# An order of its own for each engine's jobs, in place of equal steps of one tile

## The chip, the cores and the metric

The kernel runs on one core of one Trainium2 chip. The metric is device microseconds of one execution, lower is better. Engines are named as in the profile: PE (TensorE, the matrix engine), DVE (VectorE), ACT (ScalarE), POOL (GpSimd), SP (SyncE, which here only starts DMAs). Each engine works its own queue strictly in the order written; semaphores tie them together.

## What is computed

The input is 64 sequences of 64 features and 256 times. Windows of 8 times are pooled to 32 positions with softmax weights; then come one attention layer (16 query heads, one key and value head, rotary positions, normed queries and keys, causal mask) and one mixture of 8 experts of which each token takes 2.

```python
def reference(x, L0_tok_w, L0_tok_b, ...):
    h = _L0_tok_ref(x, L0_tok_w, L0_tok_b)              # windows of 8: softmax of scores, weighted sum
    h = h + _L0_attn_ref(_layernorm(h, axis=-1), ...)   # q, k: rope, rmsnorm; masked softmax; out @ wo.T
    h = h + _L0_ffn_ref(_layernorm(h, axis=-1), ...)    # softmax router, top 2 of 8, gelu experts
    return h
```

## The kernel before

**Tiles and quarters.** The 64 sequences are cut into four quarters (q = 0 to 3) of 16, each into four tiles of four sequences, so there are 16 tiles (n = 0 to 15). A tile's softmax block is 128 rows by 512 columns. All arithmetic is float32, with some products as two-part float32r.

**Stages.** The pooling works in two halves of the input, each with four products `pool_sum(half, i)`; `window_sum` does the additions of some on POOL. Per quarter: `ln1`, transpose `xT`, query products `A` (four jobs), key and value product `kv`, rotation of keys on POOL (`rope`), key norm (`keys`, which also does the first layer norm of the next quarter), rotation of queries on PE (`D`, four jobs), sums of squares `ss`, transpose `ssT`, `query_scales`. Per tile: score product `S`, `by_query` (a DVE transpose out of PSUM, then the row maximum), `scale` on POOL (subtract the maximum, multiply by the query scale), `exp_out` on ACT, `sums` on DVE, `normalise` on POOL, `by_key` (a second DVE transpose), `PV` on PE, `attended_out` (a copy on ACT). Per quarter again: output product `OP`, `y_out`, `yT`, `ln2` (residual and second layer norm), `x2T`, `xs2_hi` and `xs2_lo`, router product `lg`, `router`, `gate_exp`, `top2` (20 small DVE operations), transpose `cT`, first expert product `L1`, `gelu`, gate broadcast `cb`, `gate_hidden`, second expert product `L2`, `zT`, `finish`, and a store from SP's queue.

**Order.** Each engine's program is a hand-written loop over the quarters (PE lines 142 to 207, POOL 503 to 525, ACT 713 to 770, DVE 1081 to 1129): one step per tile, in which fixed pieces of quarter r = q+1 (queries and keys), f = q-1 (output, second norm, router) and g = q-2 (experts) are laid between the softmax jobs of tiles n to n+3. The loop's last pieces follow it, and for the last quarters stand after the loop.

**PSUM.** Five regions: P0, P1, P2 of two banks and B4, B5 of one. `pe_order` gives each PE job a region. In the loop all score jobs `S` use P0, all other large jobs alternate between P1 and P2, the small ones between B4 and B5. A job waits until its region's previous user has been emptied, and its reader waits until it is filled:

```python
def claim(*key):
    r = region_of[key]
    if use_of[key] > 1:
        pe.wait_ge(freed[r], use_of[key] - 1)
    return ps[r]
```

`link` lets an engine wait for its own previous instruction (lines 412 and 786). Copies on ACT all have line 545, so the trace tells them apart by their tiles.

## Time and profile before

| | us |
|---|---|
| three timed runs | 248.94, 251.3, 252.79 (median 251.3) |
| the profiled execution, as timed | 248.79 |
| its span in the trace | 247.0 |

| engine | busy us | share of the span | instructions |
|---|---|---|---|
| PE | 190.6 | 77% | 1746 |
| DVE | 167.4 | 68% | 411 |
| ACT | 120.0 | 49% | 174 |
| POOL | 81.9 | 33% | 94 |

The mean granted clock of TensorE is 0.896 of full speed. DMA is done after about 37 us apart from the stores. PE's busy time includes 62 filler matmuls on zeros (lines L1160, 17.7 us). The busy shares are means over stages with different limits, so the times are read by stretch.

### The profile page before, as it was taken

The page shows a single profiled execution, that of the slowest core. Times are in us where ns is not written, and L with a number is a line of the kernel's source. Part 1 is how long each engine was busy: PE and PEld are TensorE (multiplying, and loading weights), DVE is VectorE, ACT ScalarE, POOL GpSimd, SP SyncE. Part 2 cuts the span into 40 slices and gives each one's busy share as a digit, 9 for nine tenths or more (in the row PEclk, how much of TensorE's full clock was granted, in tenths as well). Part 3 has the DMA queues.
Part 4 walks back from the last instruction along what each step waited for, and adds up shares of the span by engine and source line. Part 5 has one row for each costly group of instructions (what it writes and reads, how often), then busy time and mean ns, then how long its engine had stood idle before and what let it go on. Part 6 is the DMA issues. An engine that isn't in the chain of part 4 may idle for free.

```text
span 247.0 us, 4540 instructions
## 1 busy us (share of the span) xinstructions
PE 190.6 (77%) x1746; PEld 123.1 (50%) x1746; DVE 167.4 (68%) x411; ACT 120.0 (49%) x174; POOL 81.9 (33%) x94
## 2 busy tenths in 40 slices
PE   8699987942989919889993999899398178593764
PEld 4256556932667603647940565696154134271622
DVE  1068797988769683698987549898574948408451
ACT  2002278532598634289746618974744122810450
POOL 1003267014877533554333045551313333100000
PEclk9999999996799995999997699999889756997578
DMA  5699930000000000000000000000000000000000
GB/s 161 198 263 343 335 75 4 0 3 0 0 1 3 0 3 1 3 0 4 0 3 0 3 0 0 24 3 3 0 3 0 21 0 3 0 0 1 24 0 21
DMA packets 7317, 9.28 MB, mean 38 GB/s; under 512 B 1920, under 2 KB 6656, under 8 KB 7168
## 3 DMA queue, kind: packets, MB, share of 16 engines
q1 hardware_dynamic: 6464, 7.81, 10.6%
q10 hardware_dynamic: 832, 1.19, 1.7%
q8 instruction: 14, 0.23, 0.4%
q14 instruction: 7, 0.06, 0.1%
HBM read 8.47 MB, written 0.52 MB: 36 GB/s over the span
## 4 chain that ended last, share of the span: by engine, by line
PE 59%; DVE 16%; issue 10%; ACT 9%; DMA 4%; SPq 1%; DVEq 0%; ACTq 0%
PE ps_P L1264 12%; PE ps_P L1295 7%; PE ps_P L1307 6%; PE ps_P L1228 4%; DMA x_sb<-x 4%; ACT q_sb L545 3%; PE ps_B L1375 3%; PE ps_B L1247 3%; PE ps_P L1284 3%; PE ps_B L1160 3%; PE ps_P L1360 2%; PE ps_B L1332 2%; PE ps_B L1173 2%; PE ps_B L1316 2%; ACT x_sb L677 2%
## 5 line engine op out<-in xcount | busy, mean ns | idle before, releaser
L545 ACT ACTIVATE q_sb<-ps_P 128x1024 f32<-128x1024 f32 x32 | 32.5, 1027 | 27.8 <-PE ps_P L1295 24.5
L1295 PE MATMUL ps_P<-probT,x_sb 64*128 64x512 f32 x64 | 22.5, 783 | 22.6 <-issue 22.2
L432 POOL TENSOR_TENSOR sq_sb<-sq_sb,row_stat 128x512 f32<-128x512 f32 x16 | 16.8, 1052 | 61.9 <-DVE row_stat L986 61.9
L1264 PE MATMUL ps_P<-q_sb,rot_sb 128*128 128x128 f32 x256 | 31.0, 278 | 3.1 <-ACT q_sb L545 3.1
L1264 PEld LDWEIGHTS ps_P<-q_sb,rot_sb 128*128 128x128 f32 x256 | 29.3, 192 | 5.4 <-issue 5.4
L422 POOL TENSOR_TENSOR sq_sb<-sq_sb,row_stat 128x512 f32<-128x512 f32 x16 | 16.8, 1049 | 27.7 <-DVE row_stat L980 27.7
L1228 PE MATMUL ps_P<-xs,wqT 128*128 128x512 f32 x64 | 18.7, 426 | 1.2 <-DVE xs L927 0.6
L545 ACT ACTIVATE qr_sb<-ps_P 128x1024 f32<-128x1024 f32 x16 | 16.4, 1022 | 5.5 <-PE ps_P L1264 5.3
L1295 PEld LDWEIGHTS ps_P<-probT,x_sb 64*128 64x128 f32 x64 | 5.9, 215 | 25.9 <-issue 25.1
L985 DVE TENSOR_REDUCE row_stat<-sq_sb 128x16 f32<-128x512 f32 x16 | 10.9, 682 | 11.2 <-ACT sq_sb L632 11.1
L425 POOL TENSOR_TENSOR sq_sb<-sq_sb,rq 128x512 f32<-128x512 f32 x16 | 17.0, 1060 | 3.2 <-DVE rq L809 2.0
L1059 DVE TENSOR_TENSOR x_sb<-ps_P,x_sb 128x1024 f32<-128x1024 f32 x8 | 9.6, 1224 | 11.3 <-PE ps_P L1360 11.3
L1307 PE MATMUL ps_P<-q_sb,woT 64*64 64x256 f32 x256 | 16.0, 403 | 0.2 <-ACT q_sb L545 0.2
L545 ACT ACTIVATE xs<-ps_B 128x512 fp32r<-128x512 f32 x8 | 6.6, 823 | 17.8 <-PE ps_B L1324 9.3
L1228 PEld LDWEIGHTS ps_P<-xs,wqT 128*128 128x128 f32 x64 | 11.7, 198 | 6.0 <-issue 2.3
L1160 PE MATMUL ps_B<-zeros 128*64 128x256 f32 x42 | 12.7, 458 | 1.7 <-POOL zeros L487 1.2
L1307 PEld LDWEIGHTS ps_P<-q_sb,woT 64*64 64x64 f32 x256 | 10.3, 144 | 6.4 <-issue 1.9
L545 ACT ACTIVATE x_sb<-ps_B 128x256 f32<-128x256 f32 (+1 forms) x12 | 5.5, 454 | 16.4 <-PE ps_B L1375 10.3
L872 DVE TENSOR_TENSOR prod<-ps_P,x_sb 128x1024 f32<-128x1024 f32 x8 | 9.8, 1222 | 3.8 <-PE ps_P L1184 3.7
L994 DVE STREAM_TRANSPOSE probT<-sq_sb 128x512 f32<-128x512 f32 x16 | 11.2, 702 | 1.2 <-POOL sq_sb L432 1.2
L977 DVE STREAM_TRANSPOSE sq_sb<-ps_P 128x512 f32<-128x512 f32 x16 | 11.1, 695 | 0.8 <-PE ps_P L1284 0.8
L1284 PE MATMUL ps_P<-qr_sb,x_sb 64*32 64x256 f32 x256 | 11.6, 435 | 0.0
(154 smaller groups left out, 378.1 us busy)
## 6 DMA issues: line engine op xcount, KB each, us to landing
x_sb<-x SPq DMA_DIRECT2D x4, 512.0 KB, 7.8
x_sb<-x SPq DMA_DIRECT2D x2, 1024.0 KB, 10.7
rot_sb<-rot SPq DMA_DIRECT2D x1, 2048.0 KB, 13.6
cst<-const ACTq DMA_DIRECT2D x1, 565.0 KB, 4.0
qr_sb<-wq_t ACTq DMA_DIRECT2D x2, 256.0 KB, 6.7
woT<-wo_t SPq DMA_DIRECT2D x2, 256.0 KB, 12.0
out<-prod SPq DMA_DIRECT2D x4, 128.0 KB, 1.9
qr_sb<-w_t SPq DMA_DIRECT2D x2, 128.0 KB, 12.5
```

Of the source, the lines that this page charges most:

```text
L422: link(nc.gpsimd.tensor_tensor(r, r, row_stat[:, n % PROB_RING, 0, :].unsqueeze(2).to_broadcast([P, H, W]), ALU.subtract))
L425: nc.gpsimd.tensor_tensor(r, r, rq[:, n, :].unsqueeze(2).to_broadcast([P, H, W]), ALU.mult).then_inc(S["logits_ready"], 1)
L432: nc.gpsimd.tensor_tensor(r, r, row_stat[:, n % PROB_RING, 2, :].unsqueeze(2).to_broadcast([P, H, W]), ALU.mult).then_inc(S["prob_ready"], 1)
L545: return nc.scalar.activation(o, i, ACT.Copy)
L977: nc.vector.transpose(prob[:, n % PROB_RING, :, :].rearrange("p (g a) s -> p g (a s)", g=2), t[:, :].rearrange("p (g n) -> p g n", g=2)[:, ...
L994: nc.vector.transpose(probT[:, n % 2, :], flat_rows(n)).then_inc(S["prob_moved"], 1)
L1160: mm(o[0:64, 0:256], zeros[:, 0:64], zeros[:, :], start=True, stop=True)
L1228: ins = mm(o[:, 512 * a:512 * a + 512], wqT[:, part, P * p:P * p + P], xs[:, q % 2, :], start=part == 0, stop=part == 1)
L1264: i = mm(o[:, P * t:P * t + P], rot_sb[:, 8 * k + t, :], q_sb[:, q % 2, 8 * k + t, :, :].rearrange("p a b -> p (a b)"), start=True, stop=True)
L1284: i = mm(o[W * j4:W * j4 + W, 512 * h2:512 * h2 + 256], keys_sb[r, b, :], qr_sb[r, b, :, :].rearrange("p a t -> p (a t)"), start=False, st ...
L1295: i = mm(o[:, 512 * s:512 * s + 512], values_sb[r, q % 2, T, :], probT[r, n % 2, :], start=True, stop=True)
L1307: i = mm(o[64 * h2:64 * h2 + 64, 512 * bb:512 * bb + 256], woT[r, h, :], o_sb[r, q % 2, h, :], start=a == 0, stop=a == NPAIR - 1)
```

## The change

The loops of all four engines are replaced by written-out lists: every job of every engine has its own place, and the lists don't follow one step per tile any more. In `pe_order` each job has a region of its own choice, so that scores, query products, rotations, PV and expert products use P0, P1 and P2 in turn. Work of the next quarter, of the second pooling half and of the experts stands earlier or later than before. Four jobs are split in two: `scale` into `less_max` and `scale`, `by_query` into `by_query` and `row_max`, `ln2` into `y_add` and `ln2`, `top2` into `first_choice` and `second_choice`. Three semaphores are added. The job bodies stay as they were, but for the splits. The lists below are cut; DVE's is whole.

```diff
--- before.py
+++ after.py
 def pe_order():
 
-    jobs = []
...
+    p0, p1, p2, b4, b5 = "P0", "P1", "P2", "B4", "B5"
+    return [
+        (("score", 0), b4), (("wb", 0, 0), p1), (("wb", 0, 1), p2), (("hT", 0), b4), (("wb", 0, 2), p2),
+        (("score", 1), b5), (("wb", 0, 3), p0), (("xT", 0), b4), (("A", 0, 0), p1), (("A", 0, 1), p2), (("hT", 1), b4),
+        (("A", 0, 2), p0), (("kv", 0), b5), (("A", 0, 3), p1), (("wb", 1, 0), p2), (("D", 0, 0), p1), (("D", 0, 1), p0),
+        (("D", 0, 2), p2), (("ss", 0), b5), (("xT", 1), b4), (("wb", 1, 1), p1), (("wb", 1, 2), p0), (("KT", 0), b5),
+        (("ssT", 0), b4), (("A", 1, 0), p2), (("D", 0, 3), p1), (("kv", 1), b5), (("wb", 1, 3), p2), (("S", 0), p0),
+        (("A", 1, 1), p1), (("S", 1), p2), (("hT", 2), b4), (("S", 2), p1), (("A", 1, 2), p0), (("A", 1, 3), p2),
+        (("S", 3), p1), (("D", 1, 0), p0), (("D", 1, 1), p2), (("D", 1, 2), p0), (("KT", 1), b5), (("D", 1, 3), p1),
+        (("ss", 1), b4), (("S", 4), p2), (("PV", 0), p0), (("ssT", 1), b5), (("PV", 1), p2), (("S", 5), p1),
+        (("PV", 2), p0), (("PV", 3), p2), (("xT", 2), b4), (("hT", 3), b5), (("OP", 0), p2), (("A", 2, 0), p1),
+        (("yT", 0), b4), (("A", 2, 1), p2), (("kv", 2), b4), (("A", 2, 2), p1), (("S", 6), p0), (("A", 2, 3), p2),
+        (("x2T", 0), b4), (("S", 7), p1), (("D", 2, 0), p2), (("lg", 0), b4), (("D", 2, 1), p1), (("D", 2, 2), p2),
+        (("PV", 4), p1), (("D", 2, 3), p0), (("KT", 2), b4), (("L1", 0, 0), p2), (("L1", 0, 1), p0), (("S", 8), p1),
+        (("ss", 2), b4), (("PV", 5), p2), (("ssT", 2), b4), (("S", 9), p0), (("cT", 0), b5), (("PV", 6), p2),
+        (("PV", 7), p1), (("xT", 3), b4), (("S", 10), p2), (("OP", 1), p1), (("A", 3, 0), p0), (("cb", 0, 0), p2),
+        (("yT", 1), b5), (("cb", 0, 1), p1), (("A", 3, 1), p0), (("A", 3, 2), p2), (("kv", 3), b4), (("S", 11), p1),
+        (("A", 3, 3), p0), (("L2", 0), b5), (("x2T", 1), b4), (("PV", 8), p0), (("D", 3, 0), p2), (("lg", 1), b5),
+        (("D", 3, 1), p0), (("D", 3, 2), p1), (("PV", 9), p2), (("D", 3, 3), p0), (("KT", 3), b4), (("ss", 3), b5),
+        (("S", 12), p1), (("S", 13), p2), (("PV", 10), p1), (("ssT", 3), b4), (("PV", 11), p0), (("zT", 0), b4),
+        (("S", 14), p1), (("OP", 2), p2), (("S", 15), p0), (("yT", 2), b5), (("L1", 1, 0), p1), (("cT", 1), b4),
+        (("L1", 1, 1), p0), (("cb", 1, 0), p2), (("cb", 1, 1), p1), (("x2T", 2), b4), (("PV", 12), p0), (("L2", 1), b5),
+        (("PV", 13), p1), (("PV", 14), p2), (("PV", 15), p1), (("lg", 2), b5), (("OP", 3), p1), (("yT", 3), b4),
+        (("cT", 2), b4), (("L1", 2, 0), p1), (("cb", 2, 0), p2), (("x2T", 3), b5), (("L1", 2, 1), p0), (("zT", 1), b4),
+        (("lg", 3), b5), (("cb", 2, 1), p1), (("L2", 2), b4), (("L1", 3, 0), p2), (("zT", 2), b5), (("L1", 3, 1), p0),
+        (("cT", 3), b4), (("cb", 3, 0), p1), (("cb", 3, 1), p2), (("L2", 3), b5), (("zT", 3), b4),
+    ]
...
-            def scale(n):
+            def less_max(n):
 
                 pool.wait_ge(S["row_max"], n + 1)
                 r = tile_rows(n)
-                link(nc.gpsimd.tensor_tensor(r, r, row_stat[:, n % PROB_RING, 0, :].unsqueeze(2).to_broadcast([P, H, W]),
-                                             ALU.subtract))
+                nc.gpsimd.tensor_tensor(r, r, row_stat[:, n % PROB_RING, 0, :].unsqueeze(2).to_broadcast([P, H, W]),
+                                        ALU.subtract).then_inc(S["less_max"], 1)
+
+            def scale(n):
+
+                pool.wait_ge(S["less_max"], n + 1)
                 pool.wait_ge(S["scales"], n // NT + 1)
...
             pool.wait_ge(S["pool_w_ready"], 1)
...
+            wq_lo()
             window_sum(0, 2)
...
+            small_lo()
+            expert_weights()
             squares(0, 0)
-            rope(0)
             squares(0, 2)
             squares(0, 4)
+            rope(0)
             squares(0, 6)
...
+            window_sum(1, 1)
+            rope(1)
+            less_max(0)
+            less_max(1)
+            scale(0)
+            scale(1)
...
@block.scalar
...
+            exp_out(3)
+            attended_out(0)
+            attended_out(1)
+            attended_out(2)
+            attended_out(3)
+            xs_hi(2)
+            exp_out(4)
+            y_out(0)
+            xs_by_batch(2)
+            q_out(2, 0)
+            exp_out(5)
...
+            attended_out(15)
+            gate_exp(2)
             y_out(3)
+            gateT_out(2)
+            gelu(2, 0)
+            xs2_hi(3)
+            gelu(2, 1)
+            gate_exp(3)
             z_out(2)
-            xs2_hi(3)
-            gate_exp(3)
             gelu(3, 0)
+            gateT_out(3)
             gelu(3, 1)
-            gateT_out(3)
             z_out(3)
...
+            def row_max(n):
+
                 wait_freed(dve, "S", n)
                 red(row_stat[:, n % PROB_RING, 0, :], tile_rows(n), AX, ALU.max).then_inc(S["row_max"], 1)
...
-            def ln2(s):
+            def y_add(s):
...
                 tt(h2, t[:, 0:256], h, ALU.add).then_inc(is_freed("yT", s), 1)
+
+            def ln2(s):
+
                 wait_freed(dve, "yT", s)
...
-            def top2(s):
...
+            def first_choice(s):
...
+                largest(p_, m1, e1, o1)
+                stt(out=p2, in0=o1, scalar=-4.0, in1=p_, op0=ALU.mult, op1=ALU.add).then_inc(S["first_chosen"], 1)
+
+            def second_choice(s):
...
+                dve.wait_ge(S["first_chosen"], s + 1)
                 largest(p2, m2, e2, o2)
...
             ln1(0)
+            key_gains()
             pool_sum(0, 2)
             xs_lo(0)
             pool_sum(0, 3)
             pool_softmax_begin(1)
...
+            pool_softmax_end(1)
             mask_operands()
+            pool_sum(1, 0)
+            ln1(1)
             keys(0)
...
+            xs_lo(1)
+            pool_sum(1, 1)
+            pool_sum(1, 2)
+            query_scales(0)
+            pool_sum(1, 3)
+            by_query(0)
+            row_max(0)
+            by_query(1)
+            row_max(1)
+            by_query(2)
+            keys(1)
+            row_max(2)
+            by_query(3)
+            sums(0)
+            row_max(3)
+            sums(1)
+            sums(2)
+            by_key(0)
+            expert_selectors()
+            by_key(1)
+            by_query(4)
+            sums(3)
+            by_key(2)
+            by_key(3)
+            row_max(4)
+            by_query(5)
+            query_scales(1)
+            row_max(5)
+            xs_lo(2)
+            sums(4)
+            y_add(0)
+            ln2(0)
+            by_key(4)
+            sums(5)
+            by_query(6)
+            by_query(7)
+            row_max(6)
+            xs2_lo(0)
+            by_key(5)
+            row_max(7)
+            router(0)
+            keys(2)
+            first_choice(0)
+            second_choice(0)
+            sums(6)
+            sums(7)
+            by_query(8)
+            by_key(6)
+            row_max(8)
+            by_key(7)
+            query_scales(2)
+            by_query(9)
+            row_max(9)
+            xs_lo(3)
+            by_query(10)
+            row_max(10)
+            sums(8)
+            gate_hidden(0, 0)
+            y_add(1)
+            gate_hidden(0, 1)
+            ln2(1)
+            by_key(8)
+            by_query(11)
+            sums(9)
+            row_max(11)
+            xs2_lo(1)
+            by_key(9)
+            sums(10)
+            router(1)
+            keys(3)
+            first_choice(1)
+            second_choice(1)
+            sums(11)
+            by_key(10)
+            by_query(12)
+            row_max(12)
+            by_key(11)
+            by_query(13)
+            query_scales(3)
+            row_max(13)
+            by_query(14)
+            sums(12)
+            row_max(14)
+            finish(0)
+            by_key(12)
+            y_add(2)
+            by_query(15)
+            ln2(2)
+            row_max(15)
+            gate_hidden(1, 0)
+            sums(13)
+            sums(14)
+            gate_hidden(1, 1)
+            by_key(13)
+            sums(15)
+            by_key(14)
+            by_key(15)
+            xs2_lo(2)
+            router(2)
+            first_choice(2)
+            second_choice(2)
+            y_add(3)
+            ln2(3)
+            xs2_lo(3)
             gate_hidden(2, 0)
+            router(3)
+            finish(1)
             gate_hidden(2, 1)
...
+            first_choice(3)
+            second_choice(3)
             finish(2)
...
             gate_hidden(3, 0)
             gate_hidden(3, 1)
             finish(3)
```

## Rows read from the trace of the kernel before

**Rows 1.** Stretches A-D, tail: length; busy us of PE, PEld, DVE, ACT, POOL; granted clock.
```profile
51.30:91.00 39.70, 27.04 (x293) 20.11 (x293) 31.45 (x63) 22.99 (x33) 24.08 (x26) 0.91 0.01 1
91.00:131.70 40.70, 34.28 (x369) 23.00 (x369) 31.90 (x88) 25.46 (x38) 15.79 (x17) 0.92 0.01 2
131.70:174.80 43.10, 37.61 (x391) 24.62 (x391) 32.79 (x86) 28.27 (x42) 16.05 (x17) 0.92 0.01 5
174.80:212.20 37.40, 24.56 (x210) 12.65 (x210) 24.69 (x64) 13.62 (x20) 12.63 (x12) 0.77 0.01 4
212.20:247.00 34.80, 23.10 (x154) 14.36 (x154) 15.04 (x46) 10.97 (x17) 0.00 (x0) 0.80 0.02 8
```


**Rows 2.** DVE's waits in A: for whom, us in total, times, longest.
```profile
DVE row_stat L985 <- ACT sq_sb L632: 4.0, 3, 2.8
DVE prod L872 <- PE ps_P L1184: 2.8, 2, 2.0
```

**Rows 3.** DVE's waits in B.
```profile
DVE row_stat L985 <- ACT sq_sb L632: 3.7, 1, 3.7
DVE prod L1003 <- PE ps_B L1316: 2.2, 1, 2.2
DVE xs L1016 <- ACT xs L545: 0.6, 1, 0.6
```

**Rows 4.** DVE's two largest waits in C.
```profile
DVE x_sb L1059 <- PE ps_P L1360: 3.3, 2, 2.2
DVE prod L1003 <- PE ps_B L1316: 3.0, 1, 3.0
```

**Rows 5.** DVE's four largest waits in D.
```profile
DVE x_sb L1059 <- PE ps_P L1360: 3.7, 2, 3.2
DVE row_stat L985 <- ACT sq_sb L632: 3.1, 1, 3.1
DVE prod L1003 <- PE ps_B L1316: 2.9, 1, 2.9
DVE probT L994 <- POOL sq_sb L432: 1.2, 1, 1.2
```

**Rows 6.** Timeline of PE: start, duration, instruction, idle time before and releaser.
```profile
93.15 2.08 PE L1295 MATMUL ps_P<-probT,x_sb 64*128 64x512 f32 x4 [5.08 <-issue]
```

**Rows 7.** Timeline of DVE: start of `query_scales(1)`, transpose of tile 4, `by_key(3)`.
```profile
88.01 0.16 DVE L965 TENSOR_SCALAR x_sb<-ps_B 128x64 f32<-128x64 f32 x1
91.00 0.71 DVE L977 STREAM_TRANSPOSE sq_sb<-ps_P 128x512 f32<-128x512 f32 x1
92.34 0.70 DVE L994 STREAM_TRANSPOSE probT<-sq_sb 128x512 f32<-128x512 f32 x1
```

**Rows 8.** Groups of DVE: product, reduction, `xs_lo`; busy us, mean ns, idle before.
```profile
L872 DVE TENSOR_TENSOR prod<-ps_P,x_sb 128x1024 f32<-128x1024 f32 x8 | 9.8, 1222 | 3.8 <-PE ps_P L1184 3.7
L879 DVE TENSOR_REDUCE pooledT<-prod 128x128 f32<-128x1024 f32 x5 | 6.1, 1221 | 0.2
L927 DVE TENSOR_TENSOR xs<-ps_B,xs 64x512 fp32r<-64x512 f32 x4 | 4.2, 1042 | 1.6 <-ACT xs L545 1.6
```

**Rows 9.** DVE's waits from 31.7 us to tile 0's transpose.
```profile
DVE stat L940 <- POOL key_tmp L456: 1.4, 1, 1.4
DVE sq_sb L977 <- PE ps_P L1284: 0.8, 1, 0.8
```

**Rows 10.** Timeline of DVE: first operation of `top2(0)`, and the one after it.
```profile
123.02 0.14 DVE L1033 TENSOR_REDUCE r<-rt 128x4 f32<-128x32 f32 x1
127.83 0.68 DVE L985 TENSOR_REDUCE row_stat<-sq_sb 128x16 f32<-128x512 f32 x1
```

**Rows 11.** Timeline of DVE and POOL: one operation beside a POOL product, and alone.
```profile
165.64 1.06 DVE L1037 TENSOR_TENSOR rt<-rt,r 128x32 f32<-128x32 f32 x1
167.86 0.19 DVE L1037 TENSOR_TENSOR rt<-rt,r 128x32 f32<-128x32 f32 x1
165.60 1.05 POOL L425 TENSOR_TENSOR sq_sb<-sq_sb,rq 128x512 f32<-128x512 f32 x1
```

More of the change, by code:

```diff
@@ new lines, in _ @@
+            less_max(6)
+            less_max(7)
+            scale(6)
+            scale(7)
+            normalise(6)
+            normalise(7)
+            less_max(8)
+            scale(8)
+            gate_zeros()
+            less_max(9)
+            scale(9)
+            less_max(10)
+            normalise(8)
+            scale(10)
+            rope(3)
+            normalise(9)
+            less_max(11)
+            scale(11)
+            normalise(10)
+            normalise(11)
+            less_max(12)
@@ L528, in _ @@
+            scale(12)
+            less_max(13)
+            scale(13)
+            normalise(12)
+            less_max(14)
+            scale(14)
+            less_max(15)
+            scale(15)
+            normalise(13)
+            normalise(14)
+            normalise(15)
         @block.scalar
@@ new lines, in _ @@
+            q_out(2, 3)
+            xs2_hi(0)
+            q_square(2, 1)
+            q_square(2, 2)
+            q_square(2, 3)
+            q_square(2, 4)
+            qr_out(2, 0)
+            q_square(2, 5)
+            qr_out(2, 1)
+            exp_out(6)
+            exp_out(7)
+            gate_exp(0)
+            q_square(2, 6)
+            q_square(2, 7)
+            qr_out(2, 2)
+            qr_out(2, 3)
+            attended_out(4)
+            keys_in(2)
+            gelu(0, 0)
+            gelu(0, 1)
@@ new lines, in _ @@
+            ssq_out(2)
+            attended_out(5)
+            attended_out(6)
+            attended_out(7)
+            xs_hi(3)
+            exp_out(8)
+            gateT_out(0)
+            y_out(1)
+            q_out(3, 0)
+            xs_by_batch(3)
+            q_out(3, 1)
+            q_square(3, 0)
+            q_square(3, 1)
+            exp_out(9)
+            kv_out(3)
+            q_out(3, 2)
+            q_out(3, 3)
+            exp_out(10)
+            z_out(0)
+            xs2_hi(1)
```

384 lines of the change are left out of this document (114 added, 270 removed).

## The prediction

> **What bounds the kernel now.** I read the trace in this order: the table of stretches, then what VectorE waited for in each, then TensorE around one of its long gaps. I cut the run where VectorE begins tiles 4, 8 and 12, because the kernel before issues one equal step per tile [rows 1]. A is 51.3 to 91.0 us (from tile 0's transpose to tile 4's), B to 131.7 (tile 8), C to 174.8 (tile 12), D to 212.2 (the last `by_key`), and the tail runs to 247.0. The reader is to see two things. No engine is full: VectorE works 31.5 of 39.7 us in A, 31.9 of 40.7 in B, 32.8 of 43.1 in C. And the fullest engine changes: VectorE in A and D, both in B, TensorE in C (37.6 of 43.1 us).
>
> Where the rest goes is in the waits. VectorE stands 6.8 us in A, 6.5 in B, at least 6.3 in C and 10.9 in D, each time for one of four things: the exponentials, a product behind the second layer norm, the combine broadcast, a pooling product [rows 2 to 5]. TensorE stands 5.08 us before the PV of tile 3 [rows 6]. The page calls that "issue", but the queue of VectorE explains it: `query_scales(1)` and the transpose and maximum of tile 4 stand ahead of `by_key(3)`, which starts at 92.34 us and lasts 0.70, and PV starts at 93.15 [rows 6, 7]. So a job that could run waits behind jobs of another tile, and then TensorE waits too. In D and the tail the granted clock is 0.77 and 0.80 [rows 1]: such gaps also cost speed of the matmuls behind them. The kernel is bound by order, not by one engine's work.
>
> **What the change does to the work.** No arithmetic is added or removed. The four splits cost next to nothing: `less_max`/`scale`, `by_query`/`row_max`, `y_add`/`ln2` and `first_choice`/`second_choice` part where the kernel already waits for its own previous instruction, so one wait replaces another; I take 0, and at most some hundredths of a microsecond for each of 40 joints. Filler matmuls stay. The table loads of ScalarE, counted along its two orders from Exp to Gelu and back, stay eight. The stores on SP's queue follow `zT(0)` to `zT(3)` in the same sequence. On GpSimd, `expert_weights` moves ahead of the first squares and `rope(1)` and a pooling sum ahead of the first softmax job. All of that lies under VectorE's longer start; without that cover it would push tile 0 by these jobs' own length.
>
> **F, up to tile 0.** VectorE now finishes the second pooling half before tile 0: four products and two reductions of 1.22 us, `xs_lo(1)` of 1.04, and `query_scales(0)`. The last is priced by `query_scales(1)`: 88.01 to 91.00, so 3.0 us [rows 7, 8]. That is 7.3 + 1.0 + 3.0 = 11.3 us more, less the two waits of 1.4 and 0.8 us before tile 0, which have work now [rows 9]: 51.3 + 11.3 - 2.2 = 60.4 us. Tile 0 starts nine microseconds later.
>
> **A.** What moved to F leaves A, and `query_scales(1)` goes to B: 39.7 - 6.8 (waits) - 11.3 - 3.0 = 18.6 us of dense VectorE work, so tile 4 can start at 79.0 instead of 91.0.
>
> **B.** Four tiles, a layer norm, keys, scales and a choice, as before: 40.7 - 6.5 = 34.2 us dense, to 113.2. (`sums(3)`, `by_key(2)`, `by_key(6)` and `finish(0)` change sides at the cuts; in the whole sum they cancel.)
>
> **C.** VectorE has 43.1 - 6.3 = 36.8 us, TensorE 37.6 us of matmuls. TensorE gains one set of square sums and loses two first expert products, about even, so it is the fuller: 37.6 us, to 150.8.
>
> **D.** `query_scales(3)` comes in (3.0) and the choice of quarter 2 goes to the tail (123.02 to 127.83 in quarter 0: 4.8 us [rows 10]): 37.4 - 10.9 + 3.0 - 4.8 = 24.7 us, to 175.5.
>
> **Waits that stay.** Below, 0. Above, all of before: 6.8 + 6.5 + 6.3 + 10.9 = 30.5 us. I take 8, a quarter. It is not 0, since one chain still has nothing beside it: `by_key(3)`, PV(3), four copies `attended_out(0..3)` in a row on ScalarE, OP(0), `y_out(0)`, a query product, yT(0), `y_add(0)`; behind the four copies `xs_hi(2)` and `exp_out(4)` must stand, and `sums(4)` on VectorE waits for that. It is nearer 0 than 30.5, since the jobs behind each of the four waits of before now have another tile's job ahead of them: `y_add(1)` stands between two `gate_hidden`, `keys(2)` before `first_choice(0)`, `by_key(2)` and `by_key(3)` before the maximum of tile 4.
>
> **Tail.** From the last `by_key` the chain is the old one: PV, copy, OP, yT, layer norm 3, router, choice 3, broadcast, second expert product, store; 34.8 us [rows 1]. Gained: the last copy no longer stands behind four Gelus, and L2(2) is no longer ahead of yT(3). Lost: choice 2 is now done here (4.8 us, under the copy, OP and yT of the last quarter; without this cover it is all added), and a Gelu with its table load stands before `gate_exp(3)`. I set it at 34.8, between about 32 and 40.
>
> **Sum.** 175.5 + 8 + 34.8 = 218.3 us of span. The profiled execution took 248.79 us with a span of 247.0, so 1.8 us lie around it: 220.1. That is 28.7 below 248.79; the median before is 251.3, so 222.6, which I round to **222**.
>
> **A rule against it.** One choice operation of 128x32 took 1.06 us at 165.64 and 0.19 us at 167.86; in the first case a GpSimd product ran from 165.60 to 166.65, and the operation ended with it [rows 11]. The Trainium skill, "SBUF — State Buffer", section "SBUF: two separate sides", has the rule behind it: VectorE instructions with two SBUF inputs and GpSimd instructions exclude each other for a whole instruction. This row agrees. By that rule the two engines are not as independent as my sum, which adds VectorE's work as it ran beside GpSimd before.
>
> **Rivals.** *VectorE stretched by GpSimd.* GpSimd works 15.8 us of B's 40.7, but the same work will fill a shorter stretch. The kernel has sixteen chains of small VectorE operations (four each of layer norm, keys, scales, choice). If each meets one more GpSimd product, that is 16 x (1.06 - 0.19) = 14 us: 236 us. For it: row 165.64. Against it: such a loss was already in the chains that I priced, and many meet none. Chance 0.11.
>
> *The waits come back elsewhere.* Scores had P0 nearly to themselves; now all three large regions hold scores, query products, rotations, PV and expert products in turn, so a score job can wait until ScalarE or VectorE has emptied a foreign tile. If the waits are as long as before, the sum is 175.5 + 30.5 + 34.8 + 1.8 = 242.6, or 245 on the median. Only the moved pooling work then pays. For it: an engine's queue is still in order, and one late job blocks everything behind. Chance 0.15, half of it within 2% of before.
>
> *Slower: the late start is not won back.* Tile 0 comes at 60.4 instead of 51.3, and every quarter takes as long as before although its load is less, since the chain from score to PV (two transposes, maximum, three GpSimd products, exponential, sums) sets its pace: 60.4 + 39.7 + 40.7 + 43.1 + 37.4 + 34.8 + 1.8 = 257.9, or 260 on the median. It decides when A to D together need more than 151.8 us, against 160.9 before and 123.1 in my forecast. Against it: A loses 14.3 us of VectorE's own work outright. Chance 0.08.
>
> **Chances and range.** My forecast has 0.66 and by itself spans 211 (no waits, a tail 2 us shorter) to 232. To 240 the range takes in the stretched VectorE and half of the returning waits: 0.63 + 0.10 + 0.07 = 0.80. A measurement of this kernel tells about 2% from no change, 246.3 to 256.3 us. Faster: 0.66 + 0.11 + 0.08 = 0.85; within it 0.07; slower 0.08.
>
> **What would show it.** In the profile after: tile 0's transpose near 60 us, tile 4's near 79 to 82, tile 8's near 113 to 120, tile 12's near 151 to 158, the last `by_key` near 184; VectorE's waits for the exponentials and for yT below 2 us each; no gap of 5 us before a PV; a tail of 33 to 37 us. It is wrong in F if tile 0 is later than 64, wrong in the waits if C takes over 42 us, and wrong in the tail if the choice of quarter 2 ends after yT(3) has been ready for more than 2 us.

## The result and the profile after

Four runs of the changed kernel took 203.84 to 209.14 us, with a median of 207.31 us against 251.3 before: a ratio of 0.818, 95% interval 0.803 to 0.834. The ratio is formed of the two faster runs (203.84 and 206.22), since the other two lie over 1.5% above the fastest, and so it is lower than the quotient of the medians, 0.825. The forecast of 222 us had the direction and the mechanism right, but the gain is 44 us and not 29, and 207.3 lies below the forecast range of 211 to 240. The profiled execution took 209.14 us with a span of 207.3 us, so again 1.8 us lie around the span. The term by term comparison below uses this execution, which is the longest of the four.

First the table of stretches of the kernel after, cut at the same places as [rows 1]: tile 0's transpose, tile 4, tile 8, tile 12, the last `by_key`, the end. Columns: start and end, length, then busy us and number of instructions of PE, PEld, DVE, ACT, POOL, then TensorE's granted clock, the DMA share and GB/s.

```profile
63.30:79.80 16.50, 15.84 (x242) 12.32 (x242) 15.80 (x35) 12.81 (x20) 11.85 (x13) 1.00 0.01 2
79.80:115.80 36.00, 32.87 (x353) 23.79 (x355) 31.57 (x90) 26.64 (x39) 19.64 (x22) 0.95 0.01 2
115.80:150.50 34.70, 34.41 (x441) 24.71 (x429) 30.03 (x86) 28.04 (x42) 18.61 (x20) 1.00 0.01 2
150.50:174.00 23.50, 19.35 (x194) 9.61 (x183) 20.59 (x50) 13.29 (x18) 12.96 (x13) 1.00 0.02 6
174.00:207.30 33.30, 23.98 (x176) 15.48 (x176) 19.90 (x70) 14.30 (x21) 0.00 (x0) 0.95 0.04 13
```

Stretches A to D have shrunk from 160.9 to 110.7 us, and F has grown from 51.3 to 63.3 us. The engines are also full now where they weren't: in A VectorE and TensorE both work 15.8 of 16.5 us, and in C TensorE works 34.41 of 34.70 us. The lengths don't hang on this one execution: a later run of the same kernel, profiled at 204.63 us with a span of 202.8, has 62.0 us for F, 16.5, 36.0, 33.0 and 23.5 for A to D and 31.7 for the tail.

Next, what VectorE waits for in A to D together. Columns: for whom, us in all, times, longest.

```profile
DVE probT L1005 <- POOL sq_sb L337: 1.8, 3, 0.6
DVE xs L935 <- ACT xs L490: 1.4, 1, 1.4
DVE row_stat L996 <- ACT sq_sb L577: 1.3, 3, 0.7
DVE x_sb L1080 <- PE ps_P L1436: 1.1, 1, 1.1
DVE prod L1014 <- PE ps_B L1392: 1.0, 1, 1.0
```

These five are all, and they add up to 6.6 us, against the 30.5 us that stood in [rows 2 to 5] and 32.8 us with the smaller waits that those rows leave out. The exponentials (row_stat) fell from 4.0 us in A alone and 3.7 us in B alone to 1.3 us in all. Two lines of the timeline follow: PE's PV of tile 3, whose gap of 5.08 us in [rows 6] was the forecast's main witness, and VectorE's addition behind yT(3) in the tail, which begins the last second layer norm. Behind them stands the page's line of busy times.

```profile
83.82 1.13 PE L1371 MATMUL ps_P<-probT,x_sb 64*128 64x512 f32 x4 [0.17 <-issue]
182.01 0.42 DVE L1014 TENSOR_TENSOR prod<-ps_B,h_sb 128x256 f32<-128x256 f32 x1 [0.76 <-PE ps_B L1392]
```

```profile
PE 179.5 (87%) x1746; PEld 121.5 (59%) x1746; DVE 158.7 (77%) x411; ACT 118.9 (57%) x174; POOL 82.0 (40%) x94
```

The gap before PV(3) is 0.17 us now. The last line holds something that I hadn't forecast: VectorE has the same 411 instructions as before but 158.7 us of work, where it had 167.4.

### The profile page after: what moved, and what is told of

Same layout as the page of the kernel before. It is cut to its first block, busy times and chain, and to the rows that moved or that the text cites. A ratio compares the mean times of both kernels' runs of the same rounds, so it can differ in the third digit from the quotient of the medians.

```text
span 207.3 us, 4535 instructions
## 1 busy us (share of the span) xinstructions
PE 179.5 (87%) x1746; PEld 121.5 (59%) x1746; DVE 158.7 (77%) x411; ACT 118.9 (57%) x174; POOL 82.0 (40%) x94
## 4 chain that ended last, share of the span: by engine, by line
PE 44%; DVE 27%; issue 10%; ACT 8%; POOL 4%; DMA 4%; SPq 1%; DVEq 0%; POOLq 0%; ACTq 0%
PE ps_P L1340 8%; PE ps_P L1383 7%; PE ps_P L1371 5%; DMA x_sb<-x 4%; PE ps_P L1304 4%; DVE x_sb L1080 4%; PE ps_B L1249 3%; PE ps_B L1236 3%; PE ps_B L1451 3%; ACT q_sb L490 2%; DVE row_stat L996 2%; POOL sq_sb L330 2%; DVE probT L1005 2%; DVE sq_sb L985 2%; PE ps_B L1392 1%
## 5 line engine op out<-in xcount | busy, mean ns | idle before, releaser
L1340 PEld LDWEIGHTS ps_P<-q_sb,rot_sb 128*128 128x128 f32 x256 | 32.6, 209 | 5.4 <-issue 5.4
L1340 PE MATMUL ps_P<-q_sb,rot_sb 128*128 128x128 f32 x256 | 34.3, 297 | 1.5 <-ACT q_sb L490 1.5
L322 POOL TENSOR_TENSOR sq_sb<-sq_sb,row_stat 128x512 f32<-128x512 f32 x16 | 16.8, 1048 | 12.5 <-DVE row_stat L991 12.5
L1304 PE MATMUL ps_P<-xs,wqT 128*128 128x512 f32 x64 | 19.4, 436 | 1.8 <-DVE xs L935 1.8
L1371 PE MATMUL ps_P<-probT,x_sb 64*128 64x512 f32 x64 | 17.7, 635 | 1.1 <-DVE sq_sb L985 0.6
L1383 PE MATMUL ps_P<-q_sb,woT 64*64 64x256 f32 x256 | 14.7, 379 | 0.4 <-ACT q_sb L490 0.2
L577 ACT ACTIVATE sq_sb<-sq_sb 128x512 f32<-128x512 f32 x16 | 10.0, 629 | 7.7 <-POOL sq_sb L330 7.7
L1236 PE MATMUL ps_B<-zeros 128*64 128x256 f32 x42 | 11.6, 426 | 1.2 <-POOL zeros L392 1.2
L1249 PE MATMUL ps_B<-x_sb,wz 128*32 128x256 f32 x64 | 9.2, 440 | 3.6 <-DMA x_sb<-x 2.8
L1451 PE MATMUL ps_B<-x_sb,w_sb 128*64 128x256 f32 x64 | 9.7, 443 | 2.1 <-DVE x_sb L1080 2.1
L364 POOL TENSOR_TENSOR wqT<-qr_sb,wqT 128x1024 fp32r<-128x1024 f32 x1 | 2.4, 2363 | 21.6 <-ACT wqT L490 21.6
## 6 DMA issues: line engine op xcount, KB each, us to landing
x_sb<-x SPq DMA_DIRECT2D x2, 1024.0 KB, 11.7
```

Of the source, the lines that this page charges most:

```text
L322: nc.gpsimd.tensor_tensor(r, r, row_stat[:, n % PROB_RING, 0, :].unsqueeze(2).to_broadcast([P, H, W]), ALU.subtract).then_inc(S["less_max" ...
L1236: mm(o[0:64, 0:256], zeros[:, 0:64], zeros[:, :], start=True, stop=True)
L1249: i = mm(o[r:r + 32, 0:TIME], wz[:, 30 - 2 * k:62 - 2 * k], x_sb[:, NJ * hf + j, :], start=k == 0, stop=k == 7)
L1304: ins = mm(o[:, 512 * a:512 * a + 512], wqT[:, part, P * p:P * p + P], xs[:, q % 2, :], start=part == 0, stop=part == 1)
L1340: i = mm(o[:, P * t:P * t + P], rot_sb[:, 8 * k + t, :], q_sb[:, q % 2, 8 * k + t, :, :].rearrange("p a b -> p (a b)"), start=True, stop=True)
L1371: i = mm(o[:, 512 * s:512 * s + 512], values_sb[r, q % 2, T, :], probT[r, n % 2, :], start=True, stop=True)
```

## Experiments

### Is the gap before PV really the queue of VectorE?

My theory is that TensorE's "issue" gap of 5 us in the kernel before is another engine's queue: `by_key(3)` stands behind `query_scales(1)`. So in the kernel before I moved two jobs ahead of it, and changed nothing else. The rival was that PV waits for something else, and the move brings nothing.

```diff
-                by_query(n)
                 if q == 0:
+                    by_query(n)
                     query_scales(0)
                     pool_sum(1, 0)
-                else:
-                    by_key(n - 1)
...
                 if r < Q:
+                    by_query(n + 4)
+                    by_key(n + 3)
                     query_scales(r)
```

> The kernel before, one edit at each quarter's end on VectorE: the next tile's by_query and this tile's by_key go ahead of query_scales. Theory 1 (TensorE's gaps of 4 to 5 us before PV come from VectorE's queue): each of three gaps loses most of the 3.0 us of query_scales, 241 to 245 us, and PV's longest wait falls from 5.1 to about 2 us. Theory 2 (VectorE is stretched by the GpSimd product that sums releases): the first operation of query_scales takes 0.2 to 0.4 instead of 1.05 us in these three quarters. Rival (the chain through the scales is what sets the pace, and it now starts later): no faster than 249 us.

Measured: 242.7 us (242.27 to 242.98) against 251.44 us for the kernel before, ratio 0.969 [0.963, 0.975]. First the matmuls of all PVs, in the kernel before and in this run (count, busy us and mean ns, idle time before them and what ended it); then the timeline: PV of tile 3, two instructions of VectorE and the product of POOL that both overlap.

```profile
L1295 PE MATMUL ps_P<-probT,x_sb 64*128 64x512 f32 x64 | 22.5, 783 | 22.6 <-issue 22.2 <-ACT q_sb L545 0.4
L1295 PE MATMUL ps_P<-probT,x_sb 64*128 64x512 f32 x64 | 24.1, 836 | 14.1 <-issue 10.3 <-ACT x_sb L677 3.6 <-ACT q_sb L545 0.3
```

```profile
90.86 2.08 PE L1295 MATMUL ps_P<-probT,x_sb 64*128 64x512 f32 x4 [2.03 <-issue]
90.06 0.70 DVE L994 STREAM_TRANSPOSE probT<-sq_sb 128x512 f32<-128x512 f32 x1
90.91 0.41 DVE L801 TENSOR_SCALAR rq<-x_sb 128x64 int32<-128x64 int32 x1
90.22 1.05 POOL L422 TENSOR_TENSOR sq_sb<-sq_sb,row_stat 128x512 f32<-128x512 f32 x1 [0.24 <-DVE row_stat L980]
```

The gap before PV(3) fell from 5.08 us to 2.03, and the idle time before all PVs from 22.6 us to 14.1; of what is left, 3.6 us stand behind ScalarE's Gelu (x_sb L677). So the reading of [rows 6, 7] is shown: a two-place move in one engine's order, repeated in three quarters, pays 6 to 9 us of the 44. Up to 2 us of it can be VectorE's own work, which fell from 167.4 to 165.5 us. The last two lines matter too, and the section on the hardware comes back to them.

### Which part of the change pays: order, regions, splits

Three runs undo parts. The first takes the new order with the old loop's rule for PSUM regions (scores in P0, other large jobs alternating between P1 and P2, small ones between B5 and B4).

```diff
-    return [
+    listed = [
...
+    big, small, out = [0], [0], []
+    for key, region in listed:
+        if key[0] == "S":
+            region = p0
+        elif region in (p0, p1, p2):
+            region = (p1, p2)[big[0] % 2]
+            big[0] += 1
+        else:
+            region = (b5, b4)[small[0] % 2]
+            small[0] += 1
+        out.append((key, region))
+    return out
```

> The changed kernel with its job order, but PSUM regions by the rule of before: all scores in P0, the other large jobs alternating between P1 and P2, the small ones between B5 and B4. Theory 1 (the gain is VectorE's queue order: dense work plus few waits): regions matter little, 207 to 213 us. Rival (the gain needs the free placement, because scores must not queue for one region): over 220 us, with score jobs waiting for P0.

Measured: 215.93 us (215.56 to 219.11), ratio 0.864 [0.858, 0.871]. VectorE's two largest waits in its stretches A to D, and its stretches B and C:

```profile
DVE sq_sb L997 <- PE ps_P L1372: 4.7, 5, 1.9
DVE probT L1017 <- PE ps_P L1383: 3.0, 2, 1.9
```

```profile
80.60:118.80 38.20, 31.91 (x314) 21.37 (x314) 31.38 (x90) 26.09 (x38) 19.65 (x23) 0.96 0.01 1
118.80:158.15 39.35, 36.73 (x479) 25.36 (x474) 31.69 (x87) 28.66 (x43) 18.87 (x20) 1.00 0.01 2
```

The first wait is that of five transposes for scores that come late; the scores have only P0 here, which the run doesn't separate from other reasons for coming late. The second is a `by_key` whose target was still read by a late PV. Neither is among the waits of the kernel after. B is 2.2 us longer and C 4.7 us, in an execution that took 219.11 us, the longest of the four and 3 us above the others; where in it these 3 us lie isn't known. The times themselves are clear: by the medians 7 to 9 us above the runs of the kernel after. My forecast credited the regions with nothing, so this is a miss.

The second run has the new order and regions and undoes the splits: each pair of half jobs stands together again, at the place of the later or the earlier half.

```diff
             less_max(6)
-            less_max(7)
             scale(6)
+            less_max(7)
             scale(7)
...
             by_query(6)
-            by_query(7)
             row_max(6)
+            by_query(7)
+            row_max(7)
             xs2_lo(0)
             by_key(5)
-            row_max(7)
             router(0)
...
             gate_hidden(0, 0)
-            y_add(1)
             gate_hidden(0, 1)
+            y_add(1)
             ln2(1)
```

> The changed kernel with its order, but the split jobs put together again: less_max stands directly before scale, row_max directly behind by_query, y_add directly before ln2 (the two choices already stand together). Theory 1: the splits are not where the gain comes from, 206 to 211 us. Rival (the early subtraction of the maximum shortens the chain from score to PV, which sets the pace): over 215 us, with VectorE's waits for exponentials back.

Measured: 215.23 us (211.53 to 215.61). The runs spread too far for an interval; by the median and by the fastest run alike it is 8 us above the kernel after (207.31 and 203.84), and 5.5 to 8.5 us above the later runs of that kernel (206.73 and 208.42, fastest 204.63 and 205.98). This too is a miss, as I had priced the splits at nothing. POOL's three products of a tile (subtract the maximum, scale, normalise) show what moved, first in the kernel after, then with the splits undone. Columns: count, then busy us and mean ns, then idle time before them and what ended it.

```profile
L322 POOL TENSOR_TENSOR sq_sb<-sq_sb,row_stat 128x512 f32<-128x512 f32 x16 | 16.8, 1048 | 12.5 <-DVE row_stat L991 12.5
L330 POOL TENSOR_TENSOR sq_sb<-sq_sb,rq 128x512 f32<-128x512 f32 x16 | 17.6, 1104 | 6.7 <-DVE rq L817 6.2
L337 POOL TENSOR_TENSOR sq_sb<-sq_sb,row_stat 128x512 f32<-128x512 f32 x16 | 16.7, 1048 | 18.7 <-DVE row_stat L997 18.7
```

```profile
L322 POOL TENSOR_TENSOR sq_sb<-sq_sb,row_stat 128x512 f32<-128x512 f32 x16 | 17.0, 1060 | 0.9 <-DVE row_stat L991 0.8
L330 POOL TENSOR_TENSOR sq_sb<-sq_sb,rq 128x512 f32<-128x512 f32 x16 | 17.0, 1060 | 9.1 <-DVE rq L817 8.0
L337 POOL TENSOR_TENSOR sq_sb<-sq_sb,row_stat 128x512 f32<-128x512 f32 x16 | 16.7, 1048 | 35.0 <-DVE row_stat L997 35.0
```

The idle time before the three is 37.9 us after and 45.0 us with the splits undone, 7.1 us more, and it moves to `normalise`, on which `by_key` and PV wait. Idle time of GpSimd is no loss in itself; what it costs is read from VectorE. Its largest new wait in A to D is that of two `by_key` for a late PV, and all its waits there add up to 9.6 us instead of 6.6. Its work is 3.6 us longer (162.3 instead of 158.7), with the same 411 instructions. The page's line of busy times follows that wait.

```profile
DVE probT L1005 <- PE ps_P L1371: 2.0, 2, 1.4
```

```profile
PE 181.1 (85%) x1746; PEld 122.5 (57%) x1746; DVE 162.3 (76%) x411; ACT 118.7 (56%) x174; POOL 81.7 (38%) x94
```

So a split gives a place in the order that the undivided job can't have.

The third run undoes both at once, so only the order is new (its edit is the two diffs above together).

> The changed kernel's order with both other parts undone: PSUM regions by the rule of before and the split jobs together again. If regions and splits pay for different waits their losses add: 207 + 9 + 7 = 223 us (220 to 226). If they pay for the same waits: 216 to 218 us.

Measured: 218.35 us (218.23 to 221.81), ratio 0.873 [0.865, 0.882]; the kernel after, run again beside it for the comparison, took 208.42 us (205.98 to 209.04), ratio 0.832 [0.825, 0.839], and the kernel before 249.22.

> The changed kernel unaltered, on the same chip, for comparison: 204 to 209 us.

So in this one comparison the order alone takes off 30.9 us, and regions and splits together 9.9 more. Taken away alone, each cost about 8 of these 10, so what they save overlaps, and one without the other brings only 2 to 3 us (215.93 and 215.23 against 218.35). VectorE's rows agree: its waits in A to D add up to 6.6 us in the kernel after, 14.3 without the regions (in the long execution), 9.6 without the splits and 11.7 without both, and its work to 158.7, 159.0, 162.3 and 162.8 us. The losses of work stay side by side, those of waiting don't add. The regions on the old order, without anything else, have no time: with the large regions taken in turn that order locks itself up, with engines waiting for each other for ever.

### The start or the quarters?

Two runs cross the old and the new order at one point. The first has the new order up to tile 3 (with the second pooling half before tile 0), and the old order and regions from there.

```diff
             by_key(1)
-            by_query(4)
-            sums(3)
             by_key(2)
-            by_key(3)
-            row_max(4)
-            by_query(5)
+            sums(3)
             query_scales(1)
-            row_max(5)
+            by_query(4)
+            row_max(4)
+            by_key(3)
...
```

> New order on all engines up to tile 3 with the second pooling half before tile 0, and behind it the old order, one equal step per tile. Theory 1 (each stretch's gain is its own): the traces put tile 4 at 79.8 instead of 91.0 us, so about 240 us (237 to 243). Rival (the late start is not won back, as quarters take their step time whatever their load): 250 us or more.

Measured: 246.12 us (245.55 to 246.67), ratio 0.986 [0.980, 0.992]. Its stretches:

```profile
61.38:85.44 24.06, 16.42 (x243) 12.45 (x243) 21.72 (x47) 14.36 (x22) 17.56 (x19) 0.89 0.01 2
85.44:128.42 42.98, 36.71 (x383) 24.05 (x383) 32.02 (x89) 28.91 (x42) 16.47 (x18) 0.94 0.01 2
128.42:170.86 42.44, 36.98 (x391) 24.45 (x391) 32.71 (x86) 28.23 (x42) 16.03 (x17) 0.92 0.01 5
170.86:209.50 38.64, 26.22 (x210) 13.62 (x210) 24.68 (x64) 13.31 (x19) 12.62 (x12) 0.73 0.01 4
209.50:244.10 34.60, 23.23 (x154) 13.54 (x154) 15.03 (x46) 11.28 (x18) 0.00 (x0) 0.80 0.03 9
```

Tile 4 comes at 85.4 us instead of 91.0, and the old quarters then keep their pace: 43.0, 42.4 and 38.6 us where [rows 1] has 40.7, 43.1 and 37.4. The new start by itself wins 3 us (2 to 5 by the interval), where I expected about 9. The second run is the mirror image: old order and regions up to tile 3, then the new one.

```diff
-            pool_sum(1, 0)
-            ln1(1)
             keys(0)
-            xs_lo(1)
-            pool_sum(1, 1)
-            pool_sum(1, 2)
-            query_scales(0)
-            pool_sum(1, 3)
+            ln1(1)
+            pool_softmax_end(1)
             by_query(0)
             row_max(0)
+            query_scales(0)
+            pool_sum(1, 0)
...
```

> The old order on all engines up to tile 3, with the old PSUM regions, and behind it the new order of the changed kernel. Theory 1: from tile 4 on the traces give 127.5 instead of 156.0 us, so about 223 us (219 to 228). Rival (the new quarters are only fast because the new start lets work run ahead): 235 us or more.

Measured: 219.12 us (218.55 to 220.05), ratio 0.879 [0.872, 0.886]. Its stretches from tile 4 on:

```profile
91.73:126.87 35.14, 30.79 (x316) 22.98 (x320) 27.63 (x78) 22.77 (x34) 14.91 (x16) 0.87 0.01 2
126.87:161.53 34.66, 34.35 (x439) 24.69 (x429) 29.99 (x86) 28.05 (x42) 16.89 (x19) 1.00 0.01 2
161.53:185.10 23.57, 20.61 (x194) 10.64 (x183) 20.66 (x50) 13.32 (x19) 13.01 (x13) 0.93 0.02 6
185.10:216.80 31.70, 22.52 (x176) 14.56 (x176) 19.80 (x70) 14.28 (x21) 0.00 (x0) 1.00 0.04 14
```

The new quarters take 35.1, 34.7 and 23.6 us here, as in the kernel after (36.0, 34.7, 23.5). So the new quarters win 30 us behind the old start; the new start wins 12 more once the new quarters follow it, but 3 with the old ones. The "slower" rival said that the old chain keeps its pace although its load is less. These runs don't show that: B to D of the first run keep their pace with the load that they had before (VectorE's 32.0, 32.7 and 24.7 us against 31.9, 32.8 and 24.7), and in A, in the new order and with VectorE's load down from 31.5 to 21.7 us, the length fell from 39.7 to 24.1.

### Which engine sets the pace now?

My sum for A, B and D was VectorE's work. If VectorE alone set the pace, more work on it would cost its whole length, and more work elsewhere little. Three runs add work to one engine each; the kernel after, run again beside them, took 206.73 us (204.63 to 208.22), ratio 0.821 [0.813, 0.830]. Its expectation:

> The changed kernel unaltered, beside the padded ones on the same chip: 204 to 209 us. Theory: VectorE is dense from tile 0 to the last by_key (about 111 us), and waits there add up to 5 to 8 us.

VectorE first: each tile's sum over the exponentials is done twice.

```diff
+                link(red(row_stat[:, n % PROB_RING, 1, :], tile_rows(n), AX, ALU.add))
```

> The changed kernel with the sum of each tile done twice on VectorE: 16 more reductions of about 0.7 us, 11.5 us in all, the output unchanged. If VectorE sets the pace in all stretches: 10 to 12 us more than the unaltered kernel. If TensorE or the chain of each tile sets it: at most 4 us more.

Measured: 216.13 us (214.62 to 216.74), ratio 0.861 [0.854, 0.868]. VectorE's busy time grew by 9.4 us (159.1 to 168.5), and the time by 9.4 us: all of it.

TensorE next: three filler matmuls on zeros ahead of each score, into the score's own region.

```diff
+                for _ in range(3):
+                    mm(o[0:64, 0:256], zeros[:, 0:64], zeros[:, :], start=True, stop=True)
```

> The changed kernel with three filler matmuls on zeros ahead of each score job, some 0.3 us each, about 15 us in all. If VectorE alone sets the pace: at most 3 us more. If both are full in the stretches where TensorE's busy time is nearly the stretch (tiles 0 to 4 and 8 to 12): 7 to 9 us more. If TensorE sets it everywhere: 13 us or more.

Measured: 221.86 us (220.12 to 222.66), ratio 0.884 [0.876, 0.891]. The fillers as a group, and the wait of VectorE in A to D that has grown most:

```profile
L1352 PE MATMUL ps_P<-zeros 128*64 128x256 f32 x96 | 24.1, 387 | 0.3 <-ACT x_sb L490 0.3
```

```profile
DVE sq_sb L985 <- PE ps_P L1362: 7.2, 7, 1.9
```

Each filler stands as two records in the trace. They lasted 24.1 us, where I had estimated 15, and cost 15.1 us, 63% of that. VectorE now waits for scores, 7.2 us in seven places, where the kernel after has no such wait.

GpSimd last: one more addition of 1.05 us ahead of each `normalise`, on a spare tile.

```diff
+                z = zeros[:, :].unsqueeze(1).to_broadcast([P, 2, 256])
+                link(nc.gpsimd.tensor_tensor(spare[:, :].rearrange("p (a b) -> p a b", a=2), z, z, ALU.add))
```

> The changed kernel with one more GpSimd addition of 128x512 (about 1.05 us, from zeros to a spare buffer) ahead of each tile's normalise, 17 us in all. If GpSimd has slack and its products don't stretch VectorE: at most 3 us more. If each meets a chain of small VectorE operations and blocks it: 10 to 17 us more, and VectorE's busy time grows by as much.

Measured: 219.25 us (218.27 to 220.09), ratio 0.873 [0.865, 0.881]. The page's busy times and VectorE's largest wait in A to D:

```profile
PE 182.7 (84%) x1746; PEld 121.3 (56%) x1746; DVE 163.4 (75%) x411; ACT 119.4 (55%) x174; POOL 98.4 (45%) x110
```

```profile
DVE probT L1008 <- POOL sq_sb L340: 9.5, 9, 2.1
```

GpSimd has 16.0 us more (82.4 to 98.4), and 12.5 us of it arrive at the end, 78%, although GpSimd is busy for only 45% of the span. VectorE waits 9.5 us for `normalise` instead of 1.8.

So the theory that VectorE alone sets the pace falls. A tile's chain goes through TensorE, VectorE, GpSimd and ScalarE in turn, and on each of the three engines that I loaded, 63 to 100% of the added work is paid. That fits a kernel close to balance. It fits as well a chain that is itself the limit, since each pad stands on that chain; a pad beside it was not tried, nor one on ScalarE. Which part of GpSimd's 12.5 us is its place in the chain and which is VectorE being held up (VectorE's own busy time rose by 4.3 us) this run can't separate.

### A version that might beat both

The start has a stretch at a lower granted clock (0.84 from 33 to 44 us), and in the tail L2(2) stands ahead of L1(3). This run adds nine fillers to the first (the expectation says eight) and turns round the second.

```diff
-... ("wb", 0, 3): 1, ("A", 0, 0): 1,
+... ("wb", 0, 3): 1, ("A", 0, 0): 5, ("A", 0, 2): 2, ("wb", 1, 0): 3,
...
-        (("lg", 3), b5), (("cb", 2, 1), p1), (("L2", 2), b4), (("L1", 3, 0), p2), (("zT", 2), b5), (("L1", 3, 1), p0),
+        (("lg", 3), b5), (("cb", 2, 1), p1), (("L1", 3, 0), p2), (("L1", 3, 1), p0), (("L2", 2), b4), (("zT", 2), b5),
```

> The changed kernel with two edits: eight more filler matmuls in TensorE's gaps between 32 and 44 us, so that the first rotations don't run at the lower clock (7.2 us there against 5.6 in the kernel before), and the first expert products of the last quarter ahead of the second of quarter 2, so that the last Gelus start earlier. If both gaps are on the path: 1 to 2 us less than the changed kernel, 204 to 206. If VectorE covers the start and the last Gelu is not late: no change, 207.

Measured: 207.68 us (204.95 to 208.17), ratio 0.826 [0.820, 0.832], against 206.73 us in the runs of the unaltered kernel (0.821 [0.813, 0.830]): no difference that these runs can tell. The stretch from 33 to 44 us, in that later run of the kernel after and then with more fillers:

```profile
33.00:44.00 11.00, 7.77 (x32) 5.46 (x32) 9.51 (x16) 7.71 (x12) 8.20 (x12) 0.84 0.08 22
```

```profile
33.00:44.00 11.00, 10.65 (x52) 6.85 (x51) 10.12 (x15) 7.36 (x11) 7.78 (x11) 1.00 0.08 22
```

The granted clock went to 1.00, which is the level of 2.4 GHz throughout, and tile 0 came at 62.01 us instead of 61.97. VectorE is at work for 9.5 of these 11 us, so a faster TensorE had little to shorten here. What the second edit does by itself isn't shown.

## Why the prediction was right in kind and wrong in size

The forecast's terms for the span, beside what the profiled execution shows:

| term | forecast us | measured us | difference |
|---|---|---|---|
| F, to tile 0 | 60.4 | 63.3 | +2.9 |
| A | 18.6 | 16.5 | |
| B | 34.2 | 36.0 | |
| C | 37.6 | 34.7 | |
| D | 24.7 | 23.5 | |
| waits that stay | 8 | in A to D (6.6) | |
| A to D with waits | 123.1 | 110.7 | -12.4 |
| tail | 34.8 | 33.3 | -1.5 |
| span | 218.3 | 207.3 | -11.0 |

The forecast of 222.6 us, before rounding, lies 15.3 us above the measured median. 11.0 of these are the span's. The other 4.3 are no term of the kernel: the forecast added the 2.5 us by which the median before lay above the profiled execution, and after the profiled execution lies 1.8 us above the median.

**Right.** The kernel was bound by order: 5.08 us before PV(3) became 0.17, and the order alone brings 30.9 us. The step "waits that stay" was the boldest, and 6.6 us stand against 8. The exponentials cost VectorE 1.3 us and yT 1.0, both below the 2 us that I had named. Tile 0, tile 4 and tile 8 came at 63.3, 79.8 and 115.8 us, inside the marks of 64, 79 to 82 and 113 to 120; tile 12 at 150.5 was just ahead of 151, and the last `by_key` at 174.0 ten microseconds ahead of 184. The late start was won back. The tail is 33.3 us, and choice 2 was hidden as said: it ended at about 181.2 us, and then VectorE still waited 0.76 us for yT(3).

**Wrong, the step that failed: the dense work of A to D** (each stretch less its listed waits, with the jobs that move in or out). Its four terms, 18.6 + 34.2 + 37.6 + 24.7 = 115.1 us, should have been 110.7 - 6.6 = 104.1 us. The 11.0 us too much are three errors, all in how I priced the terms, and none in the claim that order binds the kernel:

- 6.7 us: I took VectorE's instructions at the length that they had before. A to D of [rows 1] have 31.45 + 31.90 + 32.79 + 24.69 = 120.83 us of VectorE's work; without the 11.3 and 4.8 us that moved out, 104.7 us should be left, and 15.80 + 31.57 + 30.03 + 20.59 = 98.0 us are. Over the whole span the same 411 instructions went from 167.4 to 158.7 us. My first rival expected 14 us of change in the other direction, from GpSimd's products in a shorter stretch. What GpSimd costs VectorE hangs on which two instructions meet, and in the new order fewer of them meet. I counted VectorE's instructions that began during a GpSimd instruction, ended within 0.1 us after it, and took over 0.1 us more than the shortest of their kind in the two traces: 25 before, with 11.2 us above the shortest, and 6 after, with 2.2. (Other long ones, nearly all beside GpSimd too, went from 3.3 to 5.9 us.) Here is the group that changed most, the first operation of `query_scales`, before and after:

```profile
L801 DVE TENSOR_SCALAR rq<-x_sb 128x64 int32<-128x64 int32 x4 | 4.2, 1051 | 0.1
```

```profile
L809 DVE TENSOR_SCALAR rq<-x_sb 128x64 int32<-128x64 int32 x4 | 1.1, 269 | 0.1
```

- 3.5 us: I took a stretch less its listed waits as dense. But A to D before were idle on VectorE for 160.9 - 120.83 = 40.1 us, of which I listed 30.5; the other 9.6 us I counted as work that must stay. 2.3 us of it were smaller waits that the trace names, and 7.3 the short pauses between instructions. 6.1 us of it are left (110.7 - 98.0 - 6.6).
- 0.8 us: for C I took TensorE's 37.6 us instead of VectorE's 36.8. That was busy time at a granted clock of 0.92. At 1.00 TensorE does 441 matmuls in 34.4 us, where 391, not all of the same jobs, took 37.6, so the term I chose as a floor was none.

**Wrong, smaller.** F came 2.9 us late, from errors that partly cancel. VectorE's work there grew by 9.2 us and not 11.3 (31.6 us up to 51.3 before, 40.8 up to 63.3 after). VectorE's idle time there grew by 2.8 us, where I had it shrink by 2.2. Half of that growth is TensorE's clock. VectorE's first operation on the pooling scores began at 14.56 us instead of 13.16, since the last 16 of the matmuls ahead of it took 3.46 us, nearly all at the lower level of 1.2 GHz. Shortly before, TensorE had stood 2.43 us for the input. In the kernel before, the same 16 took 1.06 us for each eight, at 2.4 GHz, behind a wait of 1.69 us. The first line is the last eight in the kernel before, the second the 16 in the kernel after (columns as in the table of stretches):

```profile
12.05:13.11 1.06, 1.06 (x9) 0.45 (x10) 0.00 (x0) 0.00 (x0) 0.00 (x0) 1.00 0.80 307
11.05:14.51 3.46, 3.46 (x17) 1.31 (x18) 0.00 (x0) 0.00 (x0) 0.00 (x0) 0.54 0.75 230
```

And one wait was longer than I had allowed for. The first line is VectorE's largest between 33 us and tile 0 in the kernel after (columns as for the waits above), the other two are the copies on ScalarE that it waits for:

```profile
DVE xs L935 <- ACT xs L490: 3.6, 2, 2.4
```

```profile
32.04 1.04 ACT L490 ACTIVATE xs<-ps_B 128x512 fp32r<-128x512 f32 x1 [5.01 <-PE ps_B L1282]
53.74 1.05 ACT L490 ACTIVATE xs<-ps_B 128x512 fp32r<-128x512 f32 x1 [3.23 <-PE ps_B L1282]
```

This is `xs_lo(0)` and `xs_lo(1)`. ScalarE stood idle before both copies, for the transposes xT(0) and xT(1) on TensorE; xT(1) stands in TensorE's list behind rotations and square sums, which ran until about 53.1 us. The forecast moved a job to F and didn't follow what that job waits for. In the two later runs of the kernel after tile 0 came at 61.97 and 61.40 us, so 1.3 to 1.9 of the 2.9 us are this execution's. One reading of [rows 1] was off too, with no term resting on it: in B TensorE is fuller than VectorE (34.3 us against 31.9), and in D the two are even (24.6 and 24.7).

**Wrong on the parts.** I gave the splits nothing and the regions nothing but a risk. Both are needed: without either the time is about 8 us longer, without both 10. This isn't in the sum's arithmetic, since the sum took the order to be free to run as listed; it is what that freedom rests on. The range failed at its lower end for the reason of the first two errors: 211 us meant no waits at all and a tail 2 us shorter, and it held the price of every instruction fixed.

## What to carry to other kernels

When a trace shows idle engines and many waits, follow the wait to the queue that holds up the job, and move that job: two moved lines gave 3% here, the whole order 12 to 13%, and PSUM regions and split jobs gave most of their 4% only together and on top of it. Price work that stays from the shortest instance of each instruction in the trace as one bound and from its mean as the other, since a mean taken beside another engine holds that engine's interference. Once the order is good, work added to several engines of the chain can cost: test each with a small pad (some work that changes nothing in the output) before calling one the bound.

## What the runs showed of the hardware

**The same VectorE instruction takes 0.2 to 1.06 us, by where a GpSimd product falls.** The first line is VectorE's, the second GpSimd's, in the kernel before; the third is the same VectorE instruction in the kernel after, where it met no GpSimd instruction:

```profile
88.21 1.06 DVE L801 TENSOR_SCALAR rq<-x_sb 128x64 int32<-128x64 int32 x1
88.17 1.05 POOL L432 TENSOR_TENSOR sq_sb<-sq_sb,row_stat 128x512 f32<-128x512 f32 x1 [0.52 <-DVE row_stat L986]
59.89 0.20 DVE L809 TENSOR_SCALAR rq<-x_sb 128x64 int32<-128x64 int32 x1
```

The product started 0.04 us before VectorE's instruction, and that instruction ended 0.05 us after it: 88.17 + 1.05 = 89.22 and 88.21 + 1.06 = 89.27. The meeting is built into the old order: `sums(3)` releases `normalise(3)` on GpSimd, and `query_scales(1)` stands right behind `sums(3)`. In the run with `by_key(3)` moved ahead, the same instruction starts at 90.91, near the end of a product that runs from 90.22 to 91.27, and takes 0.41 us; it again ends 0.05 us after the product. The transpose of 0.70 us at 90.06, which starts before that product and overlaps it, keeps its length (such a transpose takes 0.70 us on average in the kernel before). The Trainium skill, "SBUF — State Buffer", section "SBUF: two separate sides", says that, with certain kinds of VectorE instruction, the pair of ports which the two engines share is locked for a whole instruction by the one that starts first. The two ends agree with it; that this instruction is of such a kind, no run shows by itself. In these rows the price is what is left of GpSimd's product when VectorE's instruction starts, plus 0.05 us (1.01 and 0.36 us were left), so it is a matter of the place in the order, and moving jobs takes most of it out.

**GpSimd, busy for 41% of the span, had little room on the tiles' chain.** 16.0 us added to it, ahead of each `normalise`, cost 12.5 us of time.

**TensorE's busy time is not a floor.** PV of tile 3 is recorded with 2.08 us in the kernel before [rows 6] and with 1.13 us after, the same four matmuls. The granted clock over just these rows tells why: 0.50 before, the level of 1.2 GHz, and 1.00 after, the level of 2.4 GHz (first the kernel before, then after; columns as in the table of stretches):

```profile
93.15:95.23 2.08, 2.08 (x12) 0.58 (x19) 0.97 (x1) 0.00 (x0) 1.46 (x2) 0.50 0.01 4
83.82:84.95 1.13, 1.13 (x5) 0.37 (x6) 1.13 (x3) 0.89 (x1) 0.99 (x2) 1.00 0.00 0
```

Before the first TensorE had stood 5.08 us, before the second 0.17. In the kernel before four of the 16 PVs took 2.08 us and one 1.80, each behind a gap of 2.5 to 5.1 us (one behind 2.2 us took 1.13); in the profiled execution after, none took more than 1.13. The group of PV matmuls went from 22.5 to 17.7 us, and all 1746 matmuls from 190.6 us at a mean granted clock of 0.896 to 179.5 us at 0.959, with no change to any of them.
